# Selective scan: four of sixteen products with C become a ScalarE copy and a GpSimd multiplication

### What is the reference?

```python
dts = jnp.einsum('bkrl,kdr->bkdl', x_dbl[:, :, :R], dt_projs_weight)
Bs = x_dbl[:, :, R:R + N]
Cs = x_dbl[:, :, R + N:]
delta = jax.nn.softplus(dts + dt_projs_bias[None, :, :, None])
...
def step(h, inp):
    ut, dt, bt, ct = inp
    dA = jnp.exp(dt[..., None] * A)
    h = dA * h + (dt * ut)[..., None] * bt[:, :, None, :]
    y = jnp.sum(h * ct[:, :, None, :], axis=-1)
    return (h, y)
...
out_y = out_y + Ds.reshape(K, DI)[None, :, :, None] * xs
y = out_y[:, 0] + inv_y[:, 0] + wh_y + invwh_y
```

### Which lines change?

For states 7, 9, 11 and 12 VectorE's product is replaced: ScalarE copies `states` to the product's slot at the same place in its order (unit 4n + 1 of the following state), and GpSimd multiplies that slot by C in place, behind its unit 4m + 12. TensorE waits for that multiplication before it adds the product. The step projections, which feed the next tile's delta, come one unit sooner, some of the softplus pieces, the skip term and the additions of products one or two units later, and the operands of the first bias term (`pick`, `ones`) become bf16. GpSimd's loop over the two images is written out.

```diff
-    STEPS_AT = (3, 7, 11, 15)
+    STEPS_AT = (2, 6, 10, 14)
...
-    PLUS_AT = (12, 20, 26, 34)
+    PLUS_AT = (12, 20, 28, 36)
...
-    DELTA_AT = (26, 34, 42, 50)
+    DELTA_AT = (26, 35, 43, 51)
...
-    SKIP_AT = 50
-    PRODUCTS_AT = {51: (0, 1), 52: (2, 3), 53: (4, 5), 54: (6, 7), 55: (8, 9), 56: (10,), 57: (11,), 58: (12,), 59: (13,),
-                   61: (14,)}
+    SKIP_AT = 51
+    PRODUCTS_AT = {51: (0,), 52: (1, 2), 53: (3, 4), 54: (5, 6), 55: (7, 8), 56: (9,), 57: (10,), 58: (11,), 60: (12,),
+                   61: (13, 14)}
+    BY_GPSIMD = (7, 9, 11, 12)
+
+    TIMES_AFTER = 12
...
-    A_AT = 54
+    A_AT = 55
...
-        pick = a.sb("pick", [P, P])
-        ones = a.sb("ones", [P, HF])
+        pick = a.sb("pick", [P, P], BF16)
+        ones = a.sb("ones", [P, HF], BF16)
...
                         for m in PRODUCTS_AT.get(i, ()):
+                            if m in BY_GPSIMD:
+                                pe.wait_ge(times_done, t * len(BY_GPSIMD) + (BY_GPSIMD.index(m) + 1))
                             add_product(m, False)
...
+                        if k == 1 and n - 1 in BY_GPSIMD:
+
+                            act.wait_ge(h_used, t * U + (NK * n + USED))
+                            act.wait_ge(p_done, t * NS + (slot_freed(n - 1) + 2 + ADDED))
+                            act.activation(prod[:, (n - 1) % PR], states[:], ACT.Identity).then_inc(c_done, 1)
...
-            with pool.Fori(0, NB) as b:
+            for b in range(NB):
...
+                            m = (i - TIMES_AFTER) // NK
+                            if m in BY_GPSIMD and i == NK * m + TIMES_AFTER:
+                                pool.wait_ge(c_done, t * NS + (m + 2))
+                                pool.tensor_tensor(blocks(prod[:, m % PR]), blocks(prod[:, m % PR]),
+                                                   ct[:, b, m, :].unsqueeze(2).to_broadcast([P, BLOCKS, P]),
+                                                   ALU.mult).then_inc(times_done, 1)
...
-                            if k == 1:
+                            if k == 1 and n - 1 not in BY_GPSIMD:
```

More of the change, by code:

```diff
@@ L351, in scan, with slot_freed @@
     ADDED = NS
+    def slot_freed(n):
+        return n - PR if n >= PR else n - (NS - PR) if n < NS - PR else n - NS
     def turned(ap):
@@ L394, in scan @@
          summed, delta_ready, dtu_ready, exp_ready, g_ready, scanned, turned_back, h_used, c_done, p_done, d_ready, skipped,
-         a_made, y_evac, y_stored) = (
+         a_made, y_evac, y_stored, times_done) = (
              sems(f"scan_{n}") for n in ("wiped", "cleared", "const_loaded", "steps_loaded", "c_loaded", "c_turned", "c_ready",
@@ L398, in scan @@
                                          "dtu_ready", "exp_ready", "g_ready", "scanned", "turned_back", "h_used",
-                                         "c_done", "p_done", "d_ready", "skipped", "a_made", "y_evac", "y_stored"))
+                                         "c_done", "p_done", "d_ready", "skipped", "a_made", "y_evac", "y_stored",
+                                         "times_done"))
         block = ctx.enter_context(nc.Block())
@@ L676, in _ @@
             pool.sem_inc(g_ready, 1)
-            with pool.Fori(0, NB) as b:
+            for b in range(NB):
                 with pool.Fori(0, JT // 2) as pair:
                     for s in range(2):
-                        t = b * JT + pair * 2 + s
+                        t = pair * 2 + (b * JT + s)
                         for i in range(U):
@@ L684, in _ @@
                                 if k == 0:
-                                    pool.wait_ge(loaded[s], b * (16 * JT) + pair * 32 + 32)
+                                    pool.wait_ge(loaded[s], pair * 32 + (b * (16 * JT) + 32))
                                     pool.wait_ge(g_ready, t * U + 1)
@@ L718, in times_c @@
                                 c.unsqueeze(2).to_broadcast([P, BLOCKS, P]), ALU.mult).then_inc(c_done, 1)
-            def slot_freed(n):
-                return n - PR if n >= PR else n - (NS - PR) if n < NS - PR else n - NS
             v.memset(wdt[:].rearrange("p k d -> p (k d)"), 0.0).then_inc(wiped, 1)
```

### Where does the old version spend its time?

One profiled execution on the slowest core, in us unless ns is written; L12 is line 12 of the kernel. 1 busy time (PEld: TensorE's weight loads), 2 busy tenths in 40 slices (PEclk: granted clock), 3 DMA queues, 4 the chain that ended last, 5 costly groups with the idle time before them and its releaser, 6 DMA issues. The chain is left out here.

```text
span 7974.6 us, 82976 instructions
## 1 busy us (share of the span) xinstructions
PE 6539.4 (82%) x27725; PEld 3974.6 (50%) x27762; DVE 5707.2 (72%) x4670; ACT 4472.4 (56%) x4663; POOL 4241.2 (53%) x1818
## 2 busy tenths in 40 slices
PE   8997777777777777777777777989778889799998
PEld 3434565555555555555655554434344434345554
DVE  5545999999999999999999996421399479303551
ACT  1116777777777777777777773201388345103550
POOL 0005999999989999998999993100000058100000
PEclk9998998889999898998989898999899989899999
DMA  2121111111111111111111113101311100122112
GB/s 85 61 74 42 56 59 56 58 59 59 57 56 59 56 57 60 60 56 56 61 53 61 58 56 135 63 21 42 42 32 30 44 4 0 41 71 67 46 41 75
DMA packets 192738, 432.98 MB, mean 54 GB/s; under 512 B 70635, under 2 KB 75243, under 8 KB 192188
## 3 DMA queue, kind: packets, MB, share of 16 engines
q1 hardware_dynamic: 192396, 428.64, 16.6%
HBM read 341.15 MB, written 87.43 MB: 54 GB/s over the span
## 5 line engine op out<-in xcount | busy, mean ns | idle before, releaser
L700 POOL TENSOR_TENSOR scan_g<-scan_b_row,scan_dtu 128x1024 f32<-128x1024 f32 x1536 | 3590.8, 2379 | 338.6 <-PE scan_states L475 325.3
L711 DVE TENSOR_TENSOR_SCAN scan_dA<-scan_dA,scan_g 128x1024 f32<-128x1024 f32 x768 | 1758.3, 2289 | 206.4 <-ACT scan_dA L636 203.6
L636 ACT ACTIVATE scan_dA<-scan_delta,scan_a_par 128x1024 f32<-128x1024 f32 x1536 | 1702.8, 1117 | 310.4 <-DVE scan_g L711 286.3
L711 DVE TENSOR_TENSOR_SCAN scan_g<-scan_dA,scan_g 128x1024 f32<-128x1024 f32 x768 | 1743.4, 2270 | 96.7 <-ACT scan_dA L636 96.7
L475 PE MATMUL scan_states<-scan_ident,scan_g 128*128 128x128 f32 x6144 | 974.2, 310 | 816.9 <-DVE scan_prod L717 805.8
L475 PEld LDWEIGHTS scan_states<-scan_ident,scan_g 128*128 128x128 f32 x6144 | 823.6, 162 | 1084.3 <-issue 1057.6
L475 PE MATMUL scan_states<-scan_ident,scan_back 128*128 128x128 f32 x6144 | 947.8, 305 | 168.4 <-ACT scan_back L597 164.8
L597 ACT ACTIVATE scan_back<-scan_dA 128x1024 f32<-128x1024 f32 x769 | 786.4, 1023 | 517.3 <-DVE scan_dA L711 514.7
L475 PEld LDWEIGHTS scan_states<-scan_ident,scan_back 128*128 128x128 f32 x6144 | 810.8, 158 | 407.4 <-ACT scan_back L597 298.8
L690 POOL TENSOR_TENSOR scan_dtu<-scan_delta,scan_xc 128x1024 f32<-128x1024 f32 x96 | 252.5, 2630 | 675.3 <-ACT scan_delta L594 670.6
L1500 DVE TENSOR_REDUCE att_top<-att_ps_s 128x1 f32<-128x1024 f32 x320 | 390.7, 1221 | 245.7 <-PE att_ps_s L1401 212.0
(11 more groups left out here) (196 smaller groups left out, 8469.3 us busy)
## 6 DMA issues: line engine op xcount, KB each, us to landing
scan_b_row<-xdbl_dram SPq DMA_DIRECT2D x384, 512.0 KB, 3.6
scan_xc<-xc_dram SPq DMA_DIRECT2D x25, 512.0 KB, 3.2
y_dram<-scan_yt SPq DMA_DIRECT2D x25, 512.0 KB, 5.5
z_dram<-pin_zt SPq DMA_DIRECT2D x24, 512.0 KB, 2.7
xc_dram<-pin_xc SPq DMA_DIRECT2D x24, 512.0 KB, 4.0
out_y<-y_dram SPq DMA_DIRECT2D x4, 3072.0 KB, 11.1
out_z<-z_dram SPq DMA_DIRECT2D x4, 3072.0 KB, 12.4
proj_o<-o SPq DMA_DIRECT2D x8, 1536.0 KB, 6.6
```

The lines of the kernel that those rows point to most:

```text
L636: act.activation(dA[i % 2][:], delta[:, s, k], ACT.Exp, scale=a_par[:, s, k * NS + n:k * NS + n + 1]).then_inc(exp_ready, 1)
L700: pool.tensor_tensor(turned(unit) if k % 2 else plain(unit), plain(b_row[:, n % 2]), plain(dtu[:, k]), ALU.mult).then_inc(g_ready, 1)
L711: v.tensor_tensor_scan(x if k % 2 else y, x, y, 0.0, ALU.mult, ALU.add).then_inc(scanned, 1)
```

### How fast was the old version?

| what | us |
|---|---|
| time, median of 3 runs (lowest to highest) | 7981.97 (7977.33 to 7986.4) |
| the profiled execution, time | 7976.43 |
| the profiled execution, span | 7974.6 |
| PE busy (share of the span) | 6539.4 (82%) |
| DVE busy | 5707.2 (72%) |
| ACT busy | 4472.4 (56%) |
| POOL busy | 4241.2 (53%) |

### What happened to the run time?

New time over old: 1.0034, so close to no change.

The changed kernel takes 8006.55 us (median of 8 runs, 7986.69 to 8014.68) against 7980.25 us before (8 runs beside them): 1.0034 times the time before, with a 95% interval of 1.0024 to 1.0044. It is slower by some 26 us, where 7929 us was forecast. The profiled execution is the shortest of the eight (7986.69 us, span 7984.9 us), so its trace shows less than the median loss.

A forecast was written before the change was run, and what follows sets the result against it. VectorE was taken to set the pace at 174.1 us a tile, GpSimd second. 3 x 0.95 - 1.5 = 1.4 us plus 0.8 is 2.2 us a tile, 53 us in all: 7929 us, range 7885 to 7985.

The forecast's parts named there:

- the chain of 4.25 us: From a state's last scan: turn-back 1.02, transpose 1.09, copy 1.02, exponential 1.12 us, just inside two scans of 4.54 us.
- 0.95 us a state: At states 7, 9 and 11, the gain kept from the removed product: about 0.95 us each in a tile.
- 1.5 had been put down: State 12's slot, freed by product 0 behind the skip term: chain about 7.2 us, counted as 1.5 us lost a tile.
- 2.6 - 1.2: At state 12, a stall of some 2.6 us where 1.2 us was removed.
- 0.8 us a tile in gain: Estimated gain from projections sooner, a shorter first bias term and less crowding of ScalarE: 0.8 us a tile.
- GpSimd as the pace-setter: GpSimd's multiplications cost or wait 4 us each: tile 176 us, 8028 us in all; slower by over 0.2%: chance 0.15.

### Why was the prediction wrong?

**The main cause.** The change is slower because the four copies cost 40 us and the other shifts give back only 13; and the copies cost because those of states 7 and 11 hold back ScalarE's next exponential, and VectorE, which needs it, stands still for longer than the product that it was spared. With these two states alone moved to ScalarE and GpSimd, the kernel took 8013.65 us, and with none moved and all other shifts kept, 7966.86 us: 47 us for two states (43 us when each is set against the kernel before on its own chip). In the traces of these two the time from the start of one of VectorE's scans to the next, called the interval below, is longer by 0.86 and 1.07 us a tile at the two copies, 46 us in 24 tiles. With state 9 alone moved the kernel took 7933.87 us, 33 us less than with none. With all four copies set one unit later in ScalarE's order, and nothing else touched, it took 7950.15 us instead of 8006.55.

**The step that failed: the chain of 4.25 us.** The prediction let TensorE begin a state's last transpose as soon as ScalarE had turned the data back, and so had copy and exponential end inside the two scans that run meanwhile. TensorE is not free at that point. It begins a state only when the product of the state before is made, and then has three softplus terms of 1.88 us (work for the next tile) between the transposes. In the trace it came to state 7's last transpose 2.5 us after the data was there, and was through with it just as VectorE finished its second scan. From the end of the state's last scan to the end of the exponential it took 6.8 us, not 4.25. From there a product on VectorE costs 1.13 us, but a copy (1.02 us) and an exponential (1.11 us) with their hand-overs cost 2.25 us. The interval is 4.55 us at state 11 where it was 3.55. So a copy that starts when the product would have started costs 1 us more: where 0.95 us a state was to be gained, states 7 and 11 lost.

ScalarE worked while VectorE waited, and had 1.0 to 1.4 us of idle time around most units, but not at the place that counts. The Trainium skill, "PSUM — Partial Sum Buffer", section "Engine vs sequencer instructions", says that the queues of ScalarE, VectorE and GpSimd are strict FIFO. The trace agrees: the exponential needed only a scan that had long ended, and it stood 2.52 us behind the copy's wait and 1.02 us behind the copy.

**State 9: right, by luck.** The 0.95 us put down for it were measured as 0.98 (the two intervals around its copy fell from 5.51 to 4.53 us). Its copy waits for TensorE for 0.33 us only. Just ahead of it VectorE stands still for 2.09 us for the logarithms on ScalarE, and TensorE can catch up; that this stall is what helps was read from the order of the timeline and not tried by itself. The prediction gave states 7, 9 and 11 one and the same chain and did not name this stall. That VectorE's diagonal hides the copy was tried, by moving the diagonal four units on, and is not so: the copy then waits for the same 0.33 us.

**State 12: right in size, half of the account.** Its slot is freed late, as foreseen, and the interval there grew from 3.33 to 5.13 us, 1.8 where 1.5 had been put down (its own terms, 2.6 - 1.2, give 1.4). But with all products on VectorE and the other shifts kept it is 5.15 us too, so it comes with the shifts (the later skip term, by the order of TensorE's work) and needs no copy; and the next product's wait for TensorE went away (5.32 to 3.33 us). The prediction had no term for that.

**The shifts: other terms than foreseen.** They were put at 0.8 us a tile in gain, beside state 12. With the shifts alone the kernel is 13 us faster than before (0.9985, interval 0.9975 to 0.9994), 0.5 us a tile with state 12's late slot included. In its trace the five intervals around the earlier projections fall by 2.2 us (13.61 to 11.43); 0.74 us come back where two softplus pieces now meet in one unit, 1.06 where state 7's product waits for TensorE, and 1.8 at state 12, behind which 1.6 are gained.

**GpSimd: right, and the strongest way to lose was the wrong one.** The prediction's way to a slower kernel was GpSimd as the pace-setter. The multiplication takes 1.90 us, not 2.4. Without any of them the kernel takes 8007.61 us, the same as with them. The page of the changed kernel names GpSimd as releaser of 166 us of VectorE's idle time in front of the scans into `g`; with the multiplications gone 130 us still bear its name. GpSimd's other work does hold VectorE up in one place that no page names as a wait, a small copy ahead of the diagonal of D (last section): 7 tiles of the changed kernel lose 1.7 us each there, 12 us in all, and none does with the shifts alone.

**What stays open.** The effects of single states do not add up. States 7 and 11 cost 47 us, state 9 gives back 33, and all four cost 40, so 26 us (9 us by the loops of the traces) belong to state 12's copy or to the way in which the four act on each other; state 12 was not moved alone. With states 7 and 11 moved and state 12's product on VectorE, the interval at state 12 is 3.84 us, not 5.15.

In half of the tiles state 7's stall is 1.7 us longer, with TensorE at 1.2 GHz in one softplus term. That lengthens the wait with a copy (4.5 to 6.2 us) and with a product (3.5 to 5.2 us) alike, so it is no part of what the copy costs, and it is not due to the bf16 operands (8005.9 us with f32). What in the shifted order brings it was not found.

The median loss is also more than the 20.6 us that the loop of the profiled execution shows; the longer executions have a granted clock of 0.918 to 0.919 against its 0.922, but their tiles were not seen. One hint is in the trace of the changed kernel with the bias term in f32, an execution of 8008.89 us: 10 of its tiles lose about 1.7 us each at the small copy and at state 12, where the profiled execution of the changed kernel has 7 such tiles, and its loop is 10 us longer.

### What carries over to other kernels?

An operation moved from the busiest engine to one with spare time is paid for at its place in that engine's order: look at what it waits for there, and at what stands behind it that the busiest engine needs next. Take the time at which its input is ready from the trace of the engine that makes it, with all that this engine has queued in between, and not from the sum of durations. Price each instance by itself (here one of four gained and two lost), and prove a named releaser by taking its work away.

### What did the runs show of the hardware?

GpSimd's multiplication with C, broadcast along the last dimension and written in place, takes 1.90 us where its other multiplication of 128 x 1024 f32 takes 2.38 us. The Trainium skill, "GPSIMD Engine Reference", section "3.1 Elementwise — side-by-side cycle accounting", gives about 2.6 cycles an element for `tensor_tensor` with two inputs, and reckons at 1.2 GHz; from that page an estimate is 1024 x 2.6 / 1.2 ns = 2.2 us, between the two. The first bias term went from four f32 matmuls of 592 ns to two in bf16 of 379 ns (medians). A softplus term of TensorE that takes 1.88 us takes 3.54 us at a granted clock of 0.66, behind idle gaps of about 2 us.

VectorE's copy of 128 x 8 f32 ahead of the diagonal of D takes 0.2 us in some tiles and 1.9 us or more in others, and the traces show it to end with GpSimd's running instruction. Two places, the first in the changed kernel, the second with the copies one unit later:

```profile
961.98 4.70 POOL L717 TENSOR_TENSOR scan_g<-scan_b_row,scan_dtu 128x1024 f32<-128x1024 f32 x2 [2.18 <-PE scan_states L485]
962.47 1.90 DVE L777 COPY scan_c_last<-scan_ct 128x8 f32<-128x8 f32 x1
...
964.46 2.30 DVE L780 TENSOR_SCALAR scan_d_diag<-scan_ident,scan_d_sum 128x128 f32<-128x128 f32 x1
```

```profile
1132.15 7.03 POOL L717 TENSOR_TENSOR scan_g<-scan_b_row,scan_dtu 128x1024 f32<-128x1024 f32 x3
...
1139.30 0.29 DVE L780 TENSOR_SCALAR scan_d_diag<-scan_ident,scan_d_sum 128x128 f32<-128x128 f32 x1
...
1139.94 2.34 POOL L717 TENSOR_TENSOR scan_g<-scan_b_row,scan_dtu 128x1024 f32<-128x1024 f32 x1 [0.76 <-PE scan_states L485]
```

The ten traces hold 70 copies of over 1 us. In all of them a unit of GpSimd was running when the copy began, and the copy ended 0.02 to 0.07 us behind that unit's end (961.98 + 2.35 = 964.33 against 964.37 above). The diagonal's 128 x 128 multiplication takes 2.27 to 2.30 us with GpSimd at work and 0.28 to 0.29 us in the 14 tiles in which GpSimd stood idle all the while, as at 1139.30. So 2.0 of the diagonal's 2.3 us, in the kernel before as well, are a wait for GpSimd. This was read from the order of the timelines, and no run took GpSimd's work away there. The small copy's mean is 286 ns before, 701 ns after, 216 ns with the shifts alone and 1755 ns with states 7 and 11 alone moved.
